# Key-bias sums moved from TensorE to ScalarE and GpSimd, with another order of the opening loads

**Profile.** One profiled execution on the slowest core, in us unless ns is written; L12 is line 12 of the kernel. 1 busy time (PEld: TensorE's weight loads), 2 busy tenths in 40 slices (PEclk: granted clock), 3 DMA queues, 4 the chain that ended last, 5 costly groups with the idle time before them and its releaser, 6 DMA issues.

```text
span 2128.4 us, 29313 instructions
## 1 busy us (share of the span) xinstructions
PE 2117.0 (99%) x9311; PEld 1748.9 (82%) x9311; DVE 1646.8 (77%) x3791; ACT 784.5 (37%) x1420; POOL 627.8 (29%) x406
## 2 busy tenths in 40 slices
PE   8999999999999999999999999999999999999999
PEld 6888888888888888888888888888888888888887
DVE  7877787777878768788778877778777787777855
ACT  5242342523325243342433424334252342523321
POOL 3240423404243042431414214042240423304222
PEclk9999999999999999999999999999999999999999
DMA  6333223233232333233331333323333323233211
GB/s 163 65 94 80 66 94 79 79 79 85 80 72 79 93 85 88 51 89 89 84 94 40 103 75 99 79 58 100 66 92 79 69 89 79 79 79 90 69 40 60
DMA packets 214348, 172.08 MB, mean 81 GB/s; under 512 B 7400, under 2 KB 204016, under 8 KB 206192
## 3 DMA queue, kind: packets, MB, share of 16 engines
q1 hardware_dynamic: 213184, 170.69, 31.9%
q10 hardware_dynamic: 1072, 0.53, 0.1%
HBM read 137.63 MB, written 33.55 MB: 80 GB/s over the span
## 4 chain that ended last, share of the span: by engine, by line
PE 97%; DVE 1%; DMA 0%; SPq 0%; ACT 0%; issue 0%; DVEq 0%
PE work L907 22%; PE work L908 22%; PE work L909 22%; PE o_ps L907 11%; PE o_ps L908 11%; PE o_ps L909 11%; DMA xn<-in_x_dram 0%; DVE prob L717 0%; DVE xn L659 0%; DVE hT_lo L723 0%; SPq L246 0%; DVE stats L579 0%; DVE unused L670 0%; DVE res L776 0%; ACT hT_hi L453 0%
## 5 line engine op out<-in xcount | busy, mean ns | idle before, releaser
L809 DVE TENSOR_TENSOR prob<-e_sb,prob 128x512 f32<-128x512 f32 x256 | 223.2, 872 | 267.4 <-ACT e_sb L506 266.1
L907 PE MATMUL work<-hT_hi,uT_hi 128*128 128x512 f32 x1024 | 398.3, 389 | 0.0
L908 PE MATMUL work<-hT_lo,uT_hi 128*128 128x512 f32 x1024 | 398.3, 389 | 0.0
L909 PE MATMUL work<-hT_hi,uT_lo 128*128 128x512 f32 x1024 | 398.3, 389 | 0.0
L907 PE MATMUL o_ps<-v_hi,pT_hi 128*128 128x512 f32 x1024 | 398.3, 389 | 0.0
L908 PE MATMUL o_ps<-v_lo,pT_hi 128*128 128x512 f32 x1024 | 398.3, 389 | 0.0
L909 PE MATMUL o_ps<-v_hi,pT_lo 128*128 128x512 f32 x1024 | 398.3, 389 | 0.0
L375 POOL TENSOR_TENSOR prob_sum<-prob 128x512 f32<-128x512 f32 x32 | 41.5, 1298 | 1034.1 <-DVE prob L809 1034.1
L375 POOL TENSOR_TENSOR prob_sum<-prob_sum,prob 128x512 f32<-128x512 f32 x192 | 263.7, 1373 | 225.5 <-DVE prob L809 225.5
L506 ACT ACTIVATE e_sb<-work,s_col 128x512 f32<-128x512 f32 x256 | 175.6, 686 | 392.1 <-PE work L909 391.5
L747 DVE STREAM_TRANSPOSE prob<-adj_in 128x512 f32<-128x512 f32 x256 | 280.6, 1096 | 0.0
(11 more groups left out here) (97 smaller groups left out, 3045.6 us busy)
## 6 DMA issues: line engine op xcount, KB each, us to landing
adj_in<-in_adj_dram SPq DMA_DIRECT2D x256, 256.0 KB, 4.6
res<-in_x_dram SPq DMA_DIRECT2D x32, 1024.0 KB, 4.8
xn<-in_x_dram SPq DMA_DIRECT2D x126, 256.0 KB, 5.5
out_dram<-res SPq DMA_DIRECT2D x31, 1024.0 KB, 3.9
adj_in<-in_L_gnn_Wk_w_dram SPq DMA_DIRECT2D x4, 256.0 KB, 7.1
adj_in<-in_L_gnn_Wq_w_dram SPq DMA_DIRECT2D x4, 256.0 KB, 7.3
res<-in_L_gnn_Wv_w_dram SPq DMA_DIRECT2D x2, 512.0 KB, 8.0
out_dram<-res SPq DMA_DIRECT2D x4, 256.0 KB, 2.8
```

Source lines behind the costliest of these rows:

```text
L809: dve.tensor_tensor(prob[:, u % RING], e_sb[:, u % 2], prob[:, u % RING], ALU.mult).then_inc(prob_ready, 1)
L907: pe.matmul(out_ps, lhs_hi, rhs_hi, start=first, stop=False)
L908: pe.matmul(out_ps, lhs_hi, rhs_lo, start=False, stop=False)
L909: return pe.matmul(out_ps, lhs_lo, rhs_hi, start=False, stop=last)
```

**Starting point.**

| | us |
|---|---|
| median of 3 runs (2131.11 to 2131.66) | 2131.14 |
| profiled execution | 2130.22 |
| its span | 2128.4 |
| TensorE busy in the span | 2117.0 (99%) |
| VectorE busy | 1646.8 (77%) |
| ScalarE busy | 784.5 (37%) |
| GpSimd busy | 627.8 (29%) |

**Reference program.**

```python
# x (16, 1024, 512), adj (16, 1024, 1024), three 512x512 weights with biases
h = jnp.maximum(_layernorm(x, axis=-1), 0.0)
query = jnp.einsum('bnd,od->bno', h, Wq_w) + Wq_b
keyt = jnp.einsum('bnd,od->bno', h, Wk_w) + Wk_b
value = jnp.einsum('bnd,od->bno', h, Wv_w) + Wv_b
weight = adj * jnp.exp(jnp.einsum('bqd,bkd->bqk', query, keyt))
weight = weight / jnp.sum(weight, axis=2, keepdims=True)
return x + jnp.einsum('bqk,bkd->bqd', weight, value)
```

**Modification.** The four key-bias products and the replicated query bias go. ScalarE scales each block's rows of Wk and Wq by the bias into one row buffer each, GpSimd sums the blocks, and one product with ones sums the partitions, beside the products for `a`, after the fourth value tile. Loads: weight block 2 goes ahead of x's second half, block 3 behind it, Wv last; the weight products and Wv's transposes follow that order on TensorE. The order of work on ScalarE, GpSimd and VectorE in the opening is another: VectorE handles the first graph's tiles one by one, two values (`EARLY`) are evicted among the tiles, and the key terms wait for `c_block`. Declarations of semaphores are left out below.

```diff
     MEAN_AT, VAR_AT = 64, 128
-    WV_BANK = (0, 2, 0, 2)
+    WV_BANK = (0, 2, 1, 0)
     SUM_BANK_0 = 3
-    C_BANK, BIAS_BANK = 1, 2
+    BIAS_BANK = 2
+    A_AT, C_AT = 0, 1
+    EARLY = 2
     x_blocks = x.rearrange("b (M a c m) (g j) -> b M g c m a j", M=HALVES, a=QUADS, m=TPH, g=QUADS)
         wk_in = adj_in[:, 0].rearrange("p (c e) q -> p c (e q)", c=CH)
         wq_in = adj_in[:, 1].rearrange("p (c e) q -> p c (e q)", c=CH)
         wv_in = res
-        bq_rep = e_sb[:, 0].rearrange("p (c r) -> p c r", c=CH)
-        wq_bk = e_sb[:, 1]
-        bk_rows = (spare[:, :], prob_sum[:, :], prob[:, 2], prob[:, 3])
-        mT_full = (prob[:, 2], prob[:, 3], prob_sum[:, :], spare[:, :])
+        wk_bq, wq_bk = e_sb[:, 0], e_sb[:, 1]
+        bq_row, bk_row = prob_sum[:, :], spare[:, :]
+        mT_full = (prob[:, 2], prob[:, 3], spare[:, :], prob_sum[:, :])
         work = ctx.enter_context(nc.psum_tensor("work", [P, 4, BANK], F32))
...
             load_wq(sp, 0)
             for g in range(2):
                 load_first_x(sp, 0, g)
-            load_wk(sp, 1)
-            load_wq(sp, 1)
+            for c in range(1, CH - 1):
+                load_wk(sp, c)
+                load_wq(sp, c)
             for g in range(QUADS):
                 load_first_x(sp, 1, g)
+            load_wk(sp, CH - 1)
+            load_wq(sp, CH - 1)
             load_wv(sp, 0)
             load_wv(sp, 2)
-            for c in range(2, CH):
-                load_wk(sp, c)
-                load_wq(sp, c)
             sp.dma_start(bv_rep[:, :], bv.rearrange("(a d) -> a d", a=1).partition_broadcast(P)
                          ).then_inc(bv_loaded, 16)
-            sp.wait_ge(c_done, 1)
             sp.wait_ge(mT_done, 1)
...
                 pool.wait_ge(rstd_ready, half + 1)
                 shifts(norm_blocks(half))
-            def add_bias_rows(c):
+            def add_bk_row(c):
                 pool.wait_ge(bk_rows_ready, c + 1)
                 if c > 1:
                     pool.wait_ge(wq_bk_ready, c - 1)
-                pool.tensor_tensor(wq_bk, bk_rows[0] if c == 1 else wq_bk, bk_rows[c], ALU.add
-                                   ).then_inc(wq_bk_ready, 1)
+                pool.tensor_tensor(wq_bk, wq_bk, bk_row, ALU.add).then_inc(wq_bk_ready, 1)
+            def add_bq_row(c):
+                pool.wait_ge(bq_rows_ready, c + 1)
+                if c > 1:
+                    pool.wait_ge(wk_bq_ready, c - 1)
+                pool.tensor_tensor(wk_bq, wk_bq, bq_row, ALU.add).then_inc(wk_bq_ready, 1)
+            add_bk_row(1)
+            add_bq_row(1)
             first_normalisation(0)
-            add_bias_rows(1)
+            add_bq_row(2)
+            add_bk_row(2)
             first_normalisation(1)
-            add_bias_rows(2)
-            add_bias_rows(3)
+            add_bq_row(3)
+            add_bk_row(3)
             for e in range(CH):
                 pool.wait_ge(mT_hi_ready, e + 1)
                 pool.tensor_tensor(mT_lo[:, e], mT_full[e], mT_hi[:, e].bitcast(F32), ALU.subtract
...
                 act.wait_ge(v_done, TILES * b + i + 1)
                 act.activation(v_hi[:, i], work[:, V_BANK[i]], ACT.Copy).then_inc(v_hi_ready, 1)
-            def key_bias_rows(c):
+            def scaled_wq(c):
                 act.wait_ge(wqk_loaded[c], 32)
-                act.activation(bk_rows[c].rearrange("q (e p) -> q e p", e=CH),
+                if c > 1:
+                    act.wait_ge(wq_bk_ready, c - 1)
+                row = wq_bk if c == 0 else bk_row
+                act.activation(row.rearrange("q (e p) -> q e p", e=CH),
                                wq_in[:, c].rearrange("q (p e) -> q e p", e=CH), ACT.Copy, scale=bk_col[:, c:c + 1]
                                ).then_inc(bk_rows_ready, 1)
+            def scaled_wk(c):
+                act.wait_ge(wqk_loaded[c], 32)
+                if c > 1:
+                    act.wait_ge(wk_bq_ready, c - 1)
+                act.activation(wk_bq if c == 0 else bq_row, wk_in[:, c], ACT.Copy, scale=bq_col[:, c:c + 1]
+                               ).then_inc(bq_rows_ready, 1)
             def weights_hi(e):
                 act.activation(mT_hi[:, e].rearrange("q (e p) -> q e p", e=CH), features, ACT.Copy
                                ).then_inc(mT_hi_ready, 1)
-            def query_terms():
+            def bias_terms():
+                act.wait_ge(c_done, 1)
+                for g in range(QUADS):
+                    rows = slice(g * SQ, (g + 1) * SQ)
+                    act.activation(c_block[rows, :], o_ps[rows, C_AT, g * P:(g + 1) * P], ACT.Copy
+                                   ).then_inc(c_ready, 1)
                 act.wait_ge(a_done, 1)
-                act.activation(a_col[:, :], o_ps[:, 0, 0:CH], ACT.Copy).then_inc(a_ready, 1)
-                act.activation(bqk[:, :], o_ps[:, 0, CH:CH + 1], ACT.Copy).then_inc(a_ready, 1)
+                act.activation(a_col[:, :], o_ps[:, A_AT, 0:CH], ACT.Copy).then_inc(a_ready, 1)
+                act.activation(bqk[:, :], o_ps[:, A_AT, CH:CH + 1], ACT.Copy).then_inc(a_ready, 1)
                 act.wait_ge(a_ready, 2)
...
             def graph(b, following, first=False):
                 for i in range(TILES):
-                    if not first or i > 0:
+                    if not first or i >= EARLY:
                         values_hi(b, i)
-                    if first and 1 <= i < CH:
+                    if first and i in (2, 3):
                         weights_hi(i)
-                    if first and i == CH - 1:
-                        query_terms()
+                    if first and i == 3:
+                        bias_terms()
                 for g in range(GROUPS):
                     act.wait_ge(uT_done, GROUPS * b + g + 1)
...
             act.wait_ge(biasT_done, 1)
             act.activation(bias_col[:, :], work[:, BIAS_BANK, 0:2 * CH], ACT.Copy).then_inc(biasT_ready, 1)
             act.wait_ge(biasT_ready, 1)
-            for c in range(CH):
-                act.activation(bq_rep[:, c], ones[:, :], ACT.Copy, scale=bq_col[:, c:c + 1]
-                               ).then_inc(bq_rep_ready, 1)
-            key_bias_rows(0)
-            key_bias_rows(1)
+            for c in range(3):
+                scaled_wq(c)
+                scaled_wk(c)
             first_normalised(0)
+            scaled_wk(3)
+            first_hidden_hi(0)
+            weight_hi(0)
+            weight_hi(1)
+            weight_hi(2)
             first_normalised(1)
-            weight_hi(0)
-            first_hidden_hi(0)
-            weight_hi(1)
+            weight_hi(3)
             first_hidden_hi(1)
             first_normalised(2)
-            weight_hi(2)
-            weight_hi(3)
             first_hidden_hi(2)
+            scaled_wq(3)
             first_normalised(3)
             first_hidden_hi(3)
-            key_bias_rows(2)
-            key_bias_rows(3)
             first_normalised(4)
             first_normalised(5)
+            act.wait_ge(mT_done, 1)
+            weights_hi(0)
             first_hidden_hi(4)
-            act.wait_ge(c_done, 1)
-            for g in range(QUADS):
-                rows = slice(g * SQ, (g + 1) * SQ)
-                act.activation(c_block[rows, :], work[rows, C_BANK, g * P:(g + 1) * P], ACT.Copy
-                               ).then_inc(c_ready, 1)
+            weights_hi(1)
             first_normalised(6)
             first_hidden_hi(5)
             values_hi(0, 0)
+            values_hi(0, 1)
             first_normalised(7)
             first_hidden_hi(6)
-            act.wait_ge(mT_done, 1)
+            act.wait_ge(wk_bq_ready, CH - 1)
             act.wait_ge(wq_bk_ready, CH - 1)
-            weights_hi(0)
             first_hidden_hi(7)
             graph(0, True, first=True)
...
                 for n in blocks:
                     if n == 0:
+                        dve.wait_ge(c_ready, QUADS)
                         dve.wait_ge(xn_ready, xn_normalised(b, BLOCKS))
                     else:
...
             def graph(b, following, first=False):
                 for i in range(TILES):
-                    if not first or i > 0:
+                    if not first:
                         values_lo(b, i)
+                    elif i + EARLY < TILES:
+                        values_lo(b, i + EARLY)
                     key_terms(b, range(i * QUADS, (i + 1) * QUADS))
                 dve.wait_ge(a_ready, 2)
                 for g in range(GROUPS):
...
             mean_sums(0, 1)
             dve.wait_ge(rstd_ready, 1)
             normalise(first_by_vector(0))
+            first_transpose(0)
+            deviations(0, sum_bank, 1)
+            first_hidden_lo(0)
+            wvT_low(0)
+            wvT_low(1)
+            variance(0, sum_bank, 1)
+            wvT_low(2)
             normalise(first_by_vector(1))
-            first_transpose(0)
+            wvT_low(3)
             first_transpose(1)
-            wvT_low(0)
-            first_hidden_lo(0)
```

(88 more changed lines are left out.)

**Outcome.** Change in run time: +0.16%.

The kernel after takes 2134.33 us (median of 22 runs, 2133.86 to 2138.35), that of before 2130.99 us (22 runs, 2130.19 to 2132.90). The ratio is 1.0016, with a 95% interval of 1.0011 to 1.0022: slower by 3.3 us. The profiled execution took 2134.20 us, its span 2132.4 us, 4.0 us more than that of before.

The account below looks back on a forecast made before the run. The end of the first graph's value products was taken as the bound: starting about 2.5 us earlier, they lose this to VectorE and end about half a microsecond later, near 57.4 us. Forecast 2131.5 us, range 2129.0 to 2133.3.

Parts of the forecast that it names:

- What bounds the opening: Opening, first graph: only the end of the value products can move the time; TensorE runs without a break from 48.67 us.
- the wait and the products that left TensorE: TensorE, opening: four key-bias products (1.96 + 1.88 us) and the 1.57 us wait for c_block go; one 0.98 us product returns.
- The earlier start: TensorE, first graph: value products begin about 2.5 us earlier, then lose this again, tile by tile, to VectorE.
- The late load of x's second half: Loads: the third weight block, 0.5 MB, goes ahead of it; at 281 GB/s VectorE starts 1.9 us later.
- its sum of work stays the same: VectorE, opening: its long work starts later, but the total of that work does not change.
- That `v_lo`: VectorE: frees the eighth value tile's bank at about 54.7 us, so the value products end near 57.4 us.
- the stretch of the key terms: VectorE: four key terms, up to 1.31 us each beside GpSimd, come before the v_lo freeing the eighth tile's bank.
- The late copy of c_block: ScalarE: this 1.13 us copy stands behind the fourth value tile and all weight evictions, at about 52 us; last two tiles lose most.
- The chance that carried the most weight: Whole kernel: time within 0.2% of before, chance 0.88; faster by over 0.2% had 0.07, slower 0.05.

**Why the prediction was wrong.**

The main cause of the 3.3 us is the order in which the change makes VectorE handle the first graph's tiles 4 to 7: one at a time, each transposed by VectorE, rounded by ScalarE (`hT_hi`), and finished by VectorE (`hT_lo`), which waits meanwhile. With that order alone put back to the one in which the next tile's transpose fills the wait, the kernel took 2131.38 us instead of 2134.33 (2130.99 before), and VectorE's waits for `hT_hi` fell from 4.5 to 1.6 us. The new order of loads and the sums of the key bias were still in place in that run.

- **What bounds the opening.** The prediction said that only the end of the value products can move the time, and that VectorE, not TensorE, sets it. That held: the span from the first product with `mT` to the end is 2071.5 us in both kernels, and the last value tile waited 1.73 us for `v_lo`. Of the wait and the products that left TensorE (1.57 and 3.84 us), nothing arrived at the end.
- **The earlier start.** It was put at about 2.5 us; the first value product came 2.28 us earlier (28.14 against 30.42).
- **The late load of x's second half.** It was put at 1.9 us; VectorE's statistics started 1.69 us later (17.44 against 15.75). As a cost at the end it is not shown: in two other runs x arrived another 0.89 and 1.02 us later, and the first tile's transpose still came at the same time, since in the kernel after adds on GpSimd held VectorE for that long anyway. The load order was not put back by itself; with it in place the old order of tiles 4 to 7 is enough to take away all but 0.4 us.

**The step that failed** is the one from "its sum of work stays the same" to VectorE's time: the prediction added up the work and put new waits at nothing. The work did stay. From the statistics of x's second half to the `v_lo` that frees the eighth tile's bank, VectorE was busy for 34.86 us before and 32.23 us after, where eight key terms fewer (about 0.33 us each) stand ahead of that `v_lo`; its idle time in that stretch went from 2.17 to 8.26 us. The windows of VectorE (stretch, length, busy time, TensorE's clock, DMA share, GB/s), before and then after:

```profile
15.75:52.78 37.03, 34.86 (x88) 1.00 0.53 139
17.44:57.93 40.49, 32.23 (x72) 0.92 0.45 114
```

That `v_lo` was put at about 54.7 us and ended at 57.93; `c_block` was put at about 52 and ended at 55.79; the value products were to end at 57.4 and ended at 60.92. With the old order of tiles 4 to 7 `c_block` ended at 51.31 and the `v_lo` at 53.45 us, so the times put lie nearer to the old order than to the new one.

The waits are 4.5 us for `hT_hi` in seven tiles, against 0.7 us in one before, and 2.6 us for `c_block`. Of the 4.5 us, 2.9 us lie in tiles 4 to 7; the other 1.6 us lie in tiles 1 to 3, whose order changed too and was not put back. VectorE's timeline of the kernel before has the old order's pair, two transposes in a row and then the `hT_lo` of the first without a wait; the sum had no term for undoing it:

```profile
35.08 2.08 DVE L717 STREAM_TRANSPOSE prob<-xn 128x512 f32<-128x512 f32 x2 [0.26 <-DVE xn L659]
37.09 0.65 DVE L723 SCALAR_TENSOR_TENSOR hT_lo<-prob,hT_hi 128x512 fp32r<-128x512 f32 x1
```

The operations that GpSimd stretched moved, but did not grow. In the kernel after, GpSimd's adds and `mT_lo` lay over four of VectorE's operations, which took 1.60, 1.68, 1.37 and 1.54 us instead of 0.59, 0.69, 0.69 and 0.59, 3.6 us in all. In the kernel before they lay over others (two key terms took 1.26 and 1.31 us instead of 0.29, four normalisations 2.19 instead of 1.18, two `hT_lo` 1.99 instead of 1.38), which makes 3.6 us as well. The prediction expected the stretch of the key terms, where it hardly happened in the kernel after (0.50 us once), and not of these.

The other terms of the prediction, and what it left out:

- **The late copy of c_block** was forecast to cost most at the end. The wait was there, 2.61 us, but the copy moved forward alone gained only 0.74 us (2133.59 us): the key terms then ran beside GpSimd and two of them took 1.3 us instead of 0.3.
- **The sums of the key bias** cost time where they lie: with all but the first block's left out the kernel took 2132.37 us, 1.96 us less. One `hT_lo` fell from 1.68 to 0.69 us and a wait of 0.72 us went. This is not the price of the move, since GpSimd's adds for Wq, half of those left out, stood in the kernel before too; what the new half costs by itself was not tried. It also overlaps with the cost of the order: together the two would be more than the whole loss.
- **TensorE's clock** was not in the prediction. In the kernel after it fell to 1.2 GHz behind waits of 1.64 and 2.96 us, yet with both gaps filled by idle products of ones the kernel took 2134.16 us: no gain, since the last tiles wait for VectorE. It becomes the limit only once VectorE is out of the way: with the old order of tiles 4 to 7, the same filling gained 1.57 us more (2131.38 to 2129.81), with the `mT` products at 56.38 instead of 58.90 us.

The chance that carried the most weight, within 0.2%, held, as the slowdown is 0.16% (0.11 to 0.22%); the size did not, and the range ended 1 us too low. Why VectorE's statistics of x's second half start between 17.1 and 18.5 us in most profiled executions, and at 19.8 in one, was not tried.

**What to carry to other kernels.**

When two engines hand a tile back and forth, issue the next tile's first half ahead of the wait for this tile's second: a loop that reads more simply can turn a full engine into one that waits 0.7 us per tile. When work is moved off a busy engine, ask over which operations of its neighbours it will now lie; work on GpSimd cost VectorE about 1 us per operation beside it, in the kernel before as in the one after. A walk that adds up an engine's work misses the waits: here the work stayed and the idle time grew by 6 us. And a gap that is closed can uncover another limit at once: here the old order alone left TensorE at half its clock, and only the pair of edits showed what either was worth.

**What the runs showed of the hardware.**

VectorE's operations with two SBUF inputs, and its normalisations, all but stood still while a 128x512 add or subtraction of GpSimd ran: `hT_lo`, 0.69 us by itself, began at 29.78 us, GpSimd's add ran from 29.63 to 30.91, and `hT_lo` ended at 31.46, 0.55 us behind it. The Trainium skill, page "SBUF — State Buffer", section "SBUF: two separate sides", calls the port pair of the two engines an exclusive lock held for the whole instruction, with the loser blocked; the trace agrees for these adds. It does not for GpSimd's power of 128x16, which by the profile ran from 26.46 to 29.38 us in the kernel after while two normalisations of VectorE beside it took 0.59 us, as ever. A transpose of VectorE that began at 35.10 us, beside GpSimd's add of 34.31 to 35.60 us, took 1.09 us, as ever.

TensorE's granted clock was at one of two levels, 1.00 or 0.50 (2.4 or 1.2 GHz), and the value products 0.23 or 0.43 us apart; a window between these values holds some of both. It fell behind a wait of 2.96 us in the kernel after, and behind one of 1.77 us with VectorE's old order for tiles 4 to 7 put back; both waits followed products of one column. In the kernel before, with waits of 1.57 and 1.06 us in the same stretch, it stayed full. The length of a wait alone does not settle it: the wait of 1.64 us ahead of the first value product was followed by half the clock in the kernel after (0.52 from 30 to 32 us) and by the full clock in the run with the old order (1.00 from 28 to 32 us). Products of ones in the gaps went with full speed in the profiled executions of both runs that had them (1.00 in every window from 26 to 64 us). The Trainium skill, page "TensorE: Matmul & The Clock Gate", section "What's actually happening", names these two levels, 1.2 and 2.4 GHz, and has activity release the lower one; the runs agree, as the clock of the kernel after, 0.50 from 46 to 48 us, was back at 1.00 from 50 us on with the products running.
